# A norm in four other slots, and negative maxima copied once: a two-step attention layer on one core

### Which function is being tuned?

```python
qk = x @ W_attn + b_attn              # q, k
v = x                                 # split into heads
y = causal_attn(q, k, v)              # softmax(q k^T / 4, masked) v
e = v[:, :, 1:] - y[:, :, :-1]
k2 = x[:, :-1] @ W_k2 + b_k2
y2 = causal_attn(q[:, :, 1:], k2, e)  # then one row of zeros in front
h = layernorm(x + y @ W_proj + b_proj + y2 @ W_proj + b_proj)
out = layernorm(h + routed_ffn)       # routed_ffn shape: first entry only
```

### What does the change do?

The applies of the norm move from place 0 slot 8, place 3 slot 5, place 4 slot 4 and place 5 slot 2 to slot 6 of places 1, 2, 3 and 4. The store of the finished batch moves from place 5 slot 4 to place 4 slot 9, and the load that reuses its buffer from place 5 slot 9 to place 5 slot 5. ScalarE copies the negative maxima once, to a new tile `neg_f`; GpSimd makes the high part by a copy and the low part by a subtraction. The high part's DMA waits for the high part alone, and TensorE's next use of `misc` waits for ScalarE's copy and no longer for GpSimd's subtraction.

```diff
-  ... "apply": ((8, 8), (11, 5), (12, 4), (13, 2)), "store": ((13, 4),)}
+  ... "apply": ((9, 6), (10, 6), (11, 6), (12, 6)), "store": ((12, 9),)}
+        neg_f = sb("neg_f", [64, P])
 # SyncE
-                if (place, slot) == (5, 9) and 2 <= b < batches:
+                if (place, slot) == (5, 5) and 2 <= b < batches:
...
-                        e.wait_ge(s_negl, 2 * b + a + 1)
                         for part, tile in enumerate((neg_h, neg_l)):
+                            e.wait_ge(s_negl, 2 * (2 * b + a) + part + 1)
 # GpSimd, (7, 2) and (3, 2)
-                        e.wait_ge(s_negh, 2 * b + a + 1)
-                        e.tensor_tensor(neg_l[:, :], neg_l[:, :].bitcast(F32), neg_h[:, :].bitcast(F32), ALU.subtract).then_inc(s_negl, 1)
+                        m = 2 * b + a
+                        e.wait_ge(s_negh, m + 1)
+                        if m:
+                            e.wait_ge(s_maxrow[1 - a], 16 * MAX_PARTS * SIDES * (b + a))
+                        e.tensor_copy(neg_h[:, :], neg_f[:, :]).then_inc(s_negl, 1)
+                        e.wait_ge(s_negl, 2 * m + 1)
+                        e.tensor_tensor(neg_l[:, :], neg_f[:, :], neg_h[:, :].bitcast(F32), ALU.subtract).then_inc(s_negl, 1)
 # ScalarE, (7, 2) and (3, 2)
-                            e.wait_ge(s_maxrow[1 - a], 16 * MAX_PARTS * SIDES * (b + a))
-                        e.activation(neg_h[:, :], misc[0:64, 0:P], ACT.Copy, scale=-1.0)
-                        e.activation(neg_l[:, :].bitcast(F32), misc[0:64, 0:P], ACT.Copy, scale=-1.0).then_inc(s_negh, 1)
+                            e.wait_ge(s_negl, 2 * m)
+                        e.activation(neg_f[:, :], misc[0:64, 0:P], ACT.Copy, scale=-1.0).then_inc(s_negh, 1)
 # TensorE, ahead of the pieces of place 7 and of the output projection of place 3
-                        e.wait_ge(s_negl, 2 * ahead + 3)
+                        e.wait_ge(s_negh, 2 * ahead + 3)
...
-                        e.wait_ge(s_negl, 2 * b + 4)
+                        e.wait_ge(s_negh, 2 * b + 4)
```

More of the change, by code:

```diff
@@ L58 @@
 USUAL = {"proj": ((3, 7), (6, 7)), "added": ((4, 0), (7, 0)), "stats": ((5, 5), (6, 4), (7, 5), (8, 1)),
-         "var": ((8, 3),), "guess": ((8, 4),), "refine": ((8, 5),), "apply": ((8, 8), (11, 5), (12, 4), (13, 2)), "store": ((13, 4),)}
+         "var": ((8, 3),), "guess": ((8, 4),), "refine": ((8, 5),), "apply": ((9, 6), (10, 6), (11, 6), (12, 6)), "store": ((12, 9),)}
 LAST = {"proj": ((3, 7), (4, 7)), "added": ((3, 9), (4, 9)), "stats": ((4, 1), (4, 3), (5, 1), (5, 2)),
```

### What did one profiled run look like?

The page is one execution under the profiler, slowest core; times in us unless marked ns, Lnnn a source line. Parts: engine busy times, 40 slices in busy tenths (PEclk is TensorE's granted clock), DMA queues, the critical chain, the costliest instruction groups (busy, mean ns, idle before and its releaser), DMA issues.

```text
span 2359.1 us, 64991 instructions
## 1 busy us (share of the span) xinstructions
PE 2297.3 (97%) x19670; PEld 1321.2 (56%) x19670; DVE 2070.3 (88%) x9178; ACT 1789.1 (76%) x3456; POOL 1558.7 (66%) x2471
## 2 busy tenths in 40 slices
PE   6999999999999999999999999999999999999997
PEld 4555555555555555555555555555555555555454
DVE  5889999999999999999999899999999999999655
ACT  3577778887877788778777877877778778777753
POOL 4467766666767666776776667776666777776442
PEclk9899999999999999999999999999999999999999
DMA  7555555555555555556555556555565556555111
GB/s 120 91 88 107 105 97 102 103 99 110 107 106 106 95 108 101 98 108 116 104 97 100 102 99 112 106 109 103 97 111 97 98 110 114 105 97 91 57 50 58
DMA packets 171909, 235.09 MB, mean 100 GB/s; under 512 B 26280, under 2 KB 87344, under 8 KB 171568
## 3 DMA queue, kind: packets, MB, share of 16 engines
q1 hardware_dynamic: 170608, 229.37, 53.0%
q10 hardware_dynamic: 960, 1.57, 0.5%
HBM read 58.34 MB, written 17.30 MB: 32 GB/s over the span
## 4 chain that ended last, share of the span: by engine, by line
PE 86%; ACT 5%; issue 2%; POOL 2%; DMA 2%; DVE 1%; SPq 1%; ACTq 0%; POOLq 0%; DVEq 0%
PE out_t L675 26%; PE score_t L714 23%; PE misc L779 13%; PE score L725 9%; PE out_t L753 6%; PE misc L809 5%; ACT heads_t L596 4%; PE score L867 2%; PE misc L746 2%; SPq L385 1%; DMA stack_q<-neg_l 1%; PE score L883 1%; PE misc L792 1%; DMA stack_q<-part_l 1%; POOL prob L456 0%
## 5 line engine op out<-in xcount | busy, mean ns | idle before, releaser
L931 DVE CUSTOM_DVE_ANT_0 junk<-score,mask_rows 128x384 bf16<-128x384 f32 (+3 forms) x3584 | 1681.8, 516 | 197.4 <-PE score L725 190.4
L570 ACT ACTIVATE prob<-score_t 128x512 f32<-128x512 f32 x2560 | 1359.7, 597 | 229.8 <-PE score_t L714 225.4
L456 POOL TENSOR_SCALAR_AFFINE_SELECT prob<-prob 128x512 f32<-128x512 f32 (+1 forms) x1280 | 713.1, 562 | 600.4 <-ACT prob L570 552.3
L714 PE MATMUL score_t<-stack_q,stack_k 50*128 50x128 f32 (+5 forms) x4096 | 975.3, 358 | 12.1 <-DVE max_cols L931 5.5
L725 PE MATMUL score<-stack_k,stack_q 48*128 48x512 f32 (+3 forms) x4096 | 973.2, 348 | 2.7 <-DMA stack_q<-part_l 1.5
L714 PEld LDWEIGHTS score_t<-stack_q,stack_k 50*128 50x128 f32 (+1 forms) x4096 | 609.0, 186 | 543.9 <-ACT prob L570 304.9
L675 PE MATMUL out_t<-prob,value 128*17 128x512 f32 (+3 forms) x8192 | 657.0, 439 | 0.0
L725 PEld LDWEIGHTS score<-stack_k,stack_q 48*128 48x128 f32 x4096 | 614.5, 188 | 24.8 <-DVE max_cols L931 9.4
L931 DVE DVE_READ_ACCUMULATOR2_ANT max_cols<- 128x1 f32 x4096 | 341.2, 83 | 0.0
L675 PEld LDWEIGHTS out_t<-prob,value 128*17 128x17 f32 x8192 | 184.7, 97 | 210.5 <-issue 128.0
L486 POOL TENSOR_TENSOR part_l<-part_f,part_h 128x512 fp32r<-128x512 f32 x192 | 245.6, 1279 | 16.3
(11 more groups left out here) (99 smaller groups left out, 1731.4 us busy)
## 6 DMA issues: line engine op xcount, KB each, us to landing
stack_k<-part_h SPq DMA_DIRECT2D x512, 128.0 KB, 4.3
stack_k<-part_l SPq DMA_DIRECT2D x256, 128.0 KB, 5.2
stack_q<-part_h SPq DMA_DIRECT2D x248, 128.0 KB, 4.1
x_full<-x_turned SPq DMA_DIRECT2D x32, 512.0 KB, 13.7
x_in<-L_attn_x SPq DMA_DIRECT2D x32, 512.0 KB, 5.3
layer_out<-x_in SPq DMA_DIRECT2D x32, 512.0 KB, 5.4
stack_q<-part_l SPq DMA_DIRECT2D x124, 128.0 KB, 5.1
x_next<-L_attn_x SPq DMA_DIRECT2D x32, 384.0 KB
```

Of the source, the lines that this page charges most:

```text
L456: e.affine_select(out=view, in_=view, compare_op=ALU.is_ge, fill=0.0, base=-unit_parts(unit)[1], pattern=[[0, runs], [0, cut], [1, P]], ch ...
L570: e.activation(prob[pair % RING][:, slot % 2 * 512:slot % 2 * 512 + 512], score_t[time % KEY_DEPTH][:, :], ACT.Exp, scale=1.0 / np.sqrt(HE ...
L714: done = e.matmul(score_t[now % KEY_DEPTH][:, col:col + n], keys[rows, pair, kb * P:(kb + 1) * P], stack_q[b % 2][rows, pair, kb * P:token ...
L931: e.tensor_tensor_reduce(junk[count % JUNK][:, 0:n], score[number % MAX_DEPTH][:, col:col + n], mask, 1.0, -3e38, ALU.add, ALU.max, max_co ...
```

### How fast was the old version?

| what | value |
|---|---|
| time, median of 3 runs | 2360.48 us (2355.31 to 2364.48) |
| profiled execution: time, span | 2360.84 us, 2359.1 us |
| busy TensorE (matmul) | 2297.3 us, 97% |
| busy VectorE, ScalarE, GpSimd | 88%, 76%, 66% |
| granted clock of TensorE, mean | 0.992 |
| chain that ended last | PE 86%, ACT 5%, the rest 9% |
| one apply of the norm (ScalarE, 128x256), x128 | 593 ns |
| copies to neg_h and neg_l (ScalarE, 64x128), x64 each | 258 ns and 262 ns, the second starts 0.16 us behind the first |
| subtraction for neg_l (GpSimd), x64 | 453 ns |
| TensorE's wait for the transfer of neg_l, all | 4.7 us in 9 waits |

### What was expected?

TensorE, busy 97% of the span, was taken as the bound, its chain broken almost only by short ScalarE waits. 0.21 + 0.16 + 0.05 + 0.2 = 0.62 us per batch, some 31 batches, 19 us: 2341 us, range 2328 to 2357.

### What happened to the run time?

Change in run time: -0.3%.

The changed kernel takes 2350.48 us (median of 11 runs, 2347.24 to 2360.52) against 2359.29 us for the kernel before, run beside it (2352.01 to 2364.48): 8.8 us less by the medians. By the means of the same runs it is 7.2 us, a ratio of 0.997 with a 95% interval of 0.9956 to 0.9984. Faster, as forecast, but by less than half of the 19 us that the prediction summed up.

A forecast was written before the change was run, and what follows sets the result against it.

The forecast's parts named there:

- the outcome given the best chance: Whole kernel: faster by over 0.5%, chance 0.66; within 0.5% had 0.26, slower by over 0.5% 0.08.
- The apply in slot 8 of place 0: Ahead of unit 1, which lasts 8.59 us against 8.43 us for unit 2 with the same matmuls; moving it gains 0.16 us.
- The apply behind the heads copy in slot 2 of place 5: Unit 5, ahead of exponentials TensorE soon needs: 8.45 us against unit 4's 8.24 us; moving it gains 0.21 us.
- The applies in slots 4 and 5: The two other old norm applies on ScalarE; moving them gains 0.05 us together per batch.
- No cost in the new slot: Between exponentials 6 and 7: the apply holds ScalarE about 0.5 us, fits the 0.59 us wait before the projected copy; cost 0.
- the strongest way to a slower kernel: 0.1 us left ahead of projected copy too little; copy, exponentials 8 and 9 0.2 us late in four units; about 2380 us.
- The second copy of the maxima: ScalarE's second copy, 0.26 us long; removing it gives TensorE about 0.1 us in each of two units, 0.2 us per batch.
- ScalarE's 0.16 us: How far behind the first copy of the maxima the second starts; its removal was estimated to give TensorE about 0.1 us.
- The transfer of the low part does not land later: GpSimd gets one more copy, but the high part leaves first, so no later landing; TensorE waits only 4.7 us in all.

### Why the direction was right and the size was not

The forecast was 2341 us from 2360 us, by a sum of 0.62 us per batch; measured were 8.8 us in all, and the regular units give 0.23 us per batch. The time lies inside the stated range of 2328 to 2357 us; the outcome given the best chance, faster by over 0.5%, did not come. The main cause is VectorE: in three of the units in which the change freed ScalarE, VectorE's row maxima held TensorE already, or did as soon as ScalarE let go. With half of one row maximum left out in the two units of the negative maxima, 0.27 us of VectorE's time each, the changed kernel went from 2350.48 to 2336.98 us; with one norm statistic moved out of VectorE's busy stretch it went to 2345.15 us.

Term by term (an interval is the median time from the start of ScalarE's copy to `heads_t` in slot 2 of one place to that of the next place, read from the trace):

- The apply in slot 8 of place 0, forecast 0.16 us: right. The interval from place 0 to place 1 fell from 8.38 to 8.20 us, 0.18 us, with the applies alone moved as with the whole change. Before, the scores of slot 2 of place 1 followed ScalarE's exponential by 0.05 us and VectorE's read-out by 0.32 us, in the median, so here ScalarE did hold TensorE.
- The apply behind the heads copy in slot 2 of place 5, forecast 0.21 us: the unit did get 0.22 us shorter, but the next one got 0.15 us longer, so that 0.07 us stayed (place 5 to 6, 8.45 to 8.38 us). The failed step was to book the difference between two units as a gain that lasts, without following it into the next unit: VectorE has a norm statistic in place 5 and works without a pause behind it, so TensorE came to the slot-2 scores of the next unit before VectorE had read the bank. With the changed kernel's statistic moved by three slots the interval fell from 8.38 to 8.18 us; with the statistic moved and the apply left in its old slot it stayed at 8.45 us and the kernel at 2358.58 us.
- The applies in slots 4 and 5, forecast 0.05 us together: nothing. The intervals from place 3 to 4 and 4 to 5 stayed at 8.74 and 8.24 us.
- No cost in the new slot: right. The projected copy behind it still starts when the projection ends, with 0.12 us to spare, and the two units that got an apply and lost none last 8.43 us, as they do in runs with the applies in their old slots. So the strongest way to a slower kernel, a copy that comes 0.2 us late in four units, did not come about.
- The second copy of the maxima, forecast 0.1 us in each of two units: nothing, and this step failed altogether. With the part of the maxima alone the kernel took 2358.42 us against 2357.5 us for the kernel before, ratio 1.0004. The prediction turned most of ScalarE's 0.16 us into time of TensorE without asking what else the same matmul waits for. In slot 7 it waits for the exponential of slot 4 and for the maxima of slot 4, and the maxima ended later: with VectorE shortened and both copies kept, the matmul went 0.05 us behind the exponential, which puts ScalarE's hold 0.14 us ahead of VectorE's in the kernel before. The profile's own name for this wait, ScalarE's exponential, was misleading.
- The transfer of the low part does not land later: right. Counted from the start of the heads copy ahead of it, it landed 5.57 us later before and 5.26 us later after, in the median. TensorE's waits for it fell from 4.7 to 1.2 us, but these waits vary: the kernel before with the statistic moved had 2.5 us. In the time this could not be told from noise.

The prediction wrote that the chain of waits is "broken almost only by short waits for ScalarE" and did not speak of VectorE, which stood in the table of the profile before at 88% beside ScalarE's 76%. The Trainium skill, "Perfetto Trace Analysis", section "Identifying the Most-Contended Engine", takes occupancy as the measure for Vector, Scalar and GPSIMD and has the most-contended engine seen to first. In the two units of the negative maxima this case's runs agree: less work on VectorE in two slots was worth 13.5 us, one ScalarE instruction less in two slots nothing. In the unit of place 0 they do not: there ScalarE's apply alone was worth 0.18 us.

What stays open: the regular units give 7.1 us, against 8.8 us by the medians of the runs and 7.2 us by their means, so there may be no rest to explain. In the two profiled executions, 7.7 us apart in their spans, the time from the first heads copy to the last fell by 9.4 us, some 2.2 us more than the regular units give, and the tail behind the last copy was 2.0 us longer; that tail varies from 70.8 to 74.5 us over the eight profiled executions.

### What carries over to other kernels?

A wait has as many ends as the instruction has semaphores: before a wait is booked as a gain, list every producer that the instruction waits for and take the second-latest end as the limit; the lag from a producer's end to the consumer's start (here 0.12 us behind VectorE, both before and after, and 0.05 us behind ScalarE once VectorE was shorter) tells which one it is better than the name in the profile. In a loop of equal units, one event per unit with medians by place tells apart effects of 0.02 us that the time of the whole kernel cannot. A piece of work whose removal is worth nothing can be worth something once the engine behind it is relieved: one copy against two was worth 0 us with VectorE as it was, and 9.6 us with VectorE shorter by 0.27 us in two units, of which some 3 us lie in the regular units.

### What did the runs show that was not expected?

The two ways out of the same wait add up unevenly. The statistic's move in place 5 was worth nothing with the old applies (8.45 us both times from place 5 to 6) and 0.20 us with the new ones. The two moves together were worth 0.27 us, more than the 0.21 us that the prediction took from the difference to the neighbouring unit, and of this the applies alone had only 0.07 us.

Part of a gain can also be given back one interval later. With half a row maximum left out and both copies kept, the interval from place 7 to 0 fell by 0.26 us, though on the held scores of slot 7 ScalarE's limit leaves only 0.14 us. The interval behind it, from place 0 to 1, rose from 8.20 to 8.28 us, so that 0.18 us stayed; the last 0.04 us were not followed.

When units get shorter, TensorE waits more for the transfer of the low part: its total wait on TensorE was 4.7 us at 67.78 us per batch in the kernel before, 5.4 us at 67.56 us with the applies moved, and 13.7 us at 67.24 us with half a row maximum left out as well, with the same two copies of the maxima. These are single traces.
